# First attention of a float32 network: the engines' orders written out across batches, value products in halves of 256 queries, weights folded in other banks and at other times

## The diff under test

The loops over quarters are replaced by one list for each engine, in which `x_0` to `x_3` are the batches i to i-3 and each entry names one batch's step. A value product of 512 queries is issued as two of 256 (`meet`, half 0 and 1), which need not stand next to each other; the fold of a layer has four steps on TensorE, three for the takers. `EARLY` is 4: layers 0 to 3 are folded through two banks of `s_ps` in iterations 0 and 1, before the first second scores, with the copies on ScalarE; layers 4 and 5 go through `f_ps` slots in iterations 8 to 10 with the copies on VectorE. The gained W1 and the folded W1 have SBUF tensors of their own; the folded `mvo` has two places each for the early layers. The other seven batches' tokens are turned at one place of iteration 0 (`turn_others`), all after the first steps of layer 2. A projection signals each of its two products alone; the stacked parts have one semaphore for each of three buffers; GpSimd and SyncE have new orders too.

```diff
-        def stages(body):
-            for s in range(B + 3):
-                body(s, known(s), known(s - 1), known(s - 2), known(s - 3))
+        def bodies(body):
+            for i in range(B + 3):
+                body(*(known(i - k) for k in range(4)))
+        def folds(n, layer):
+            return n == (0 if layer < EARLY else B - 1)
...
# TensorE
-            def pv(b, q):
+            def meet(n, q, half):
...
+                lo = N // 2 * half
                 for c in range(4):
-                    last = pe.matmul(pv_ps[32 * c:32 * c + 32, :], va[:, b % 3, kt, 4 * j + c, :], pt[:, (QUADS * b + q) % 3, c, :],
-                                     start=(kt == 0), stop=(kt == T - 1), skip_group_check=True)
+                    last = pe.matmul(pv_ps[32 * c:32 * c + 32, lo:lo + N // 2], va[:, n % 3, kt, 4 * j + c, :], pt[:, (QUADS * n + q) % 3, c, lo:lo + N // 2],
+                                     start=(kt == 0 and half == 0), stop=(kt == T - 1), skip_group_check=True)
+            def fold(n, i):
+                layer, part = i // 4, i % 4
...
+                f = s_ps[:, 0:2] if layer < EARLY else f_ps[:, where["fold", layer, kind]]
...
-            def body(s, a, n, b, past):
...
+            def body(x_0, x_1, x_2, x_3):
+                project(x_0, 0); project(x_0, 1); second(x_2, 1); first(x_2, 31); meet(x_3, 15, 0); first(x_1, 0); second(x_2, 2)
+                meet(x_3, 15, 1); fold(x_3, 18); transposed_maxima(x_2, 1); second(x_2, 3); meet(x_2, 0, 0); fold(x_1, 11)
+                first(x_1, 1); project(x_0, 2); project(x_0, 3); second(x_2, 4); first(x_1, 2); fold(x_1, 12); meet(x_2, 0, 1)
+                fold(x_0, 0); out(x_3, 3); fold(x_3, 19); fold(x_3, 20); fold(x_3, 21); fold(x_3, 22); fold(x_3, 23); second(x_2, 5)
+                fold(x_0, 1); first(x_1, 3); second(x_2, 6); first(x_1, 4); meet(x_2, 1, 0); second(x_2, 7); values(x_0)
+                first(x_1, 5); meet(x_2, 1, 1); second(x_2, 8); first(x_1, 6); meet(x_2, 2, 0); second(x_2, 9); fold(x_0, 2)
+                first(x_1, 7); meet(x_2, 2, 1); first(x_1, 8); second(x_2, 10); meet(x_2, 3, 0); meet(x_2, 3, 1); second(x_2, 11)
+                first(x_1, 9); out(x_2, 0); fold(x_0, 3); second(x_2, 12); first(x_1, 10); meet(x_2, 4, 0); second(x_2, 13)
+                fold(x_0, 4); first(x_1, 11); fold(x_0, 5); meet(x_2, 4, 1); first(x_1, 12); second(x_2, 14); fold(x_0, 6)
+                meet(x_2, 5, 0); meet(x_2, 5, 1); first(x_1, 13); second(x_2, 15); meet(x_2, 6, 0); first(x_1, 14); second(x_2, 16)
+                fold(x_0, 7); meet(x_2, 6, 1); first(x_1, 15); second(x_2, 17); meet(x_2, 7, 0); meet(x_2, 7, 1); first(x_1, 16)
+                second(x_2, 18); fold(x_1, 13); first(x_1, 17); meet(x_2, 8, 0); second(x_2, 19); out(x_2, 1); second(x_2, 20)
+                first(x_1, 18); meet(x_2, 8, 1); transposed_maxima(x_1, 0); second(x_2, 21); fold(x_0, 8); first(x_1, 19)
+                fold(x_0, 9); turn_others(x_0); meet(x_2, 9, 0); second(x_2, 22); fold(x_0, 10); first(x_1, 20); meet(x_2, 9, 1)
+                second(x_2, 23); fold(x_1, 14); first(x_1, 21); meet(x_2, 10, 0); second(x_2, 24); first(x_1, 22); meet(x_2, 10, 1)
+                second(x_2, 25); first(x_1, 23); meet(x_2, 11, 0); second(x_2, 26); first(x_1, 24); meet(x_2, 11, 1); second(x_2, 27)
+                first(x_1, 25); fold(x_2, 17); second(x_2, 28); first(x_1, 26); meet(x_2, 12, 0); meet(x_2, 12, 1); second(x_2, 29)
+                fold(x_1, 15); first(x_1, 27); meet(x_2, 13, 0); fold(x_1, 16); meet(x_2, 13, 1); second(x_2, 30); first(x_1, 28)
+                meet(x_2, 14, 0); second(x_2, 31); first(x_1, 29); meet(x_2, 14, 1); out(x_2, 2); second(x_1, 0); first(x_1, 30)
...
# VectorE
+            def body(x_0, x_1, x_2, x_3):
+                products(x_0, 0, 1); maxima(x_2, 31); maxima(x_1, 0); negate(x_2, 1); maxima(x_1, 1); products(x_0, 2, 3)
+                maxima(x_1, 2); output(x_3, 3); take_late(x_3, 2); gain_late(x_3, 1); take_late(x_3, 3); take_late(x_3, 4)
+                take_late(x_3, 5); maxima(x_1, 3, 4, 5, 6, 7, 8, 9); output(x_2, 0); normalise_others(x_0)
+                maxima(x_1, 10, 11, 12, 13, 14, 15, 16, 17); output(x_2, 1); maxima(x_1, 18); negate(x_1, 0); maxima(x_1, 19, 20, 21)
+                take_late(x_2, 1); maxima(x_1, 22); gain_late(x_2, 0); maxima(x_1, 23, 24, 25, 26, 27); take_late(x_1, 0)
+                maxima(x_1, 28, 29); output(x_2, 2); maxima(x_1, 30)
...
# ScalarE
+            def body(x_0, x_1, x_2, x_3):
+                exponentials(x_2, 3, 4); take(x_3, 3); exponentials(x_2, 5, 6, 7, 8, 9, 10, 11, 12, 13, 14, 15); gain_early(x_0, 0)
+                take_early(x_0, 0); take_early(x_0, 1); take_early(x_0, 2); gain_early(x_0, 1); pass_on(x_0, 0); take_early(x_0, 3)
+                take_early(x_0, 4); take_early(x_0, 5); take_early(x_0, 6); copy_values(x_0)
+                exponentials(x_2, 16, 17, 18, 19, 20, 21); pass_on(x_0, 1); take(x_2, 0)
+                exponentials(x_2, 22, 23, 24, 25, 26, 27, 28, 29, 30, 31, 32, 33, 34, 35); take(x_2, 1); exponentials(x_2, 36)
+                take_early(x_1, 9); exponentials(x_2, 37, 38); gain_early(x_1, 3); take_early(x_1, 10); exponentials(x_2, 39)
+                take_early(x_0, 7); exponentials(x_2, 40); gain_early(x_0, 2); exponentials(x_2, 41, 42, 43, 44, 45, 46, 47)
+                copy_others(x_0); exponentials(x_2, 48); take_early(x_1, 11); exponentials(x_2, 49); take_early(x_0, 8)
+                exponentials(x_2, 50, 51, 52, 53, 54); take(x_2, 2); exponentials(x_2, 55, 56); pass_on(x_0, 2)
+                exponentials(x_2, 57, 58, 59); pass_on(x_1, 3); exponentials(x_2, 60, 61, 62, 63); exponentials(x_1, 0, 1, 2)
...
# GpSimd
+            def body(x_0, x_1, x_2, x_3):
+                cut_maxima(x_2, 1); cut_sums(x_0, 0); cut_sums(x_0, 1); cut_maxima(x_1, 0); add_tokens(x_2)
```

More of the change, by code:

```diff
@@ L87 @@
 GROUPS_LN = ((0, 1), (1, 4), (4, 8))
[L88 to L92, removed]
+OTHERS = range(1, B)
+EARLY = 4
 def global_attention_part(nc, x_dram, w_dram, rope_dram, ident_dram, X, sum_dram, parts_dram, maxes_dram, d):
@@ L170, in global_attention_part @@
         parts_out = [tally(f"{n}_parts_out", 16) for n in "qk"]
-        stacked = tally("stacked", 16 * 4 * len(TERMS))
+        stacked = [tally(f"stacked_{k}", 16 * 4 * len(TERMS)) for k in range(3)]
         f_ready = tally("f_ready", 32)
@@ L215, in _, with store_late, send_parts, stack @@
             sp.wait_ge(ks_set, 1)
+            def store_late(n, i):
+                layer = EARLY + i
+                if not folds(n, layer):
+                    return
+                sp.wait_ge(late_taken.sem, late_taken.at(i, 3))
+                sp.dma_start(d["mvo"][layer].rearrange("p h c -> p (h c)"), folded_vo[layer]).then_inc(late_stored.sem, 16)
+                sp.dma_start(d["w1c"][layer], folded_1[:, layer % 2]).then_inc(late_stored.sem, 16)
+            def send_parts(n, i):
+                if n is None:
+                    return
+                sp.wait_ge(full_ready.sem, full_ready.at(n, 6 * i + 6))
+                sp.dma_start(parts_dram[n, :, i], parts[:, i]).then_inc(parts_out[i].sem, 16)
+            def stack(n, i):
+                if n is None:
+                    return
+                if n >= 3:
+                    sp.wait_ge(s_ready.sem, s_ready.at(n - 3, 64))
+                sp.wait_ge(parts_out[i].sem, parts_out[i].at(n, 16))
+                dst = (qs, ks)[i]
+                for z in range(2):
+                    for j, term in enumerate(TERMS):
+                        at = 64 * z + GD * j
+                        src = parts_dram[n, :, i, term[i]].rearrange("(hp z d) n -> z d hp n", z=2, d=GD)
+                        sp.dma_start(dst[at:at + GD, n % 3], src[z]).then_inc(stacked[n % 3].sem, 16)
             def send_maxima(n, h):
+                if n is None:
+                    return
                 sp.wait_ge(cut_done.sem, cut_done.at(n, 5 * h + 5))
@@ L264, in _ @@
+            bodies(body)
             sp.wait_ge(stored.sem, stored.at(B - 1, 16))
-            sp.wait_ge(early_stored.sem, early_stored.at(len(EARLY) - 1, 32))
-            sp.wait_ge(later_stored.sem, later_stored.at(len(LATER) - 1, 32))
+            for k in range(2):
+                sp.wait_ge(early_stored[k].sem, early_stored[k].at(EARLY // 2 - 1, 32))
+            sp.wait_ge(late_stored.sem, late_stored.per)
         @block.tensor
@@ L288, in turn_tokens, with project, values @@
                 last.then_inc(lt_ready.sem, 1)
-            def project(a, side):
-                if (a, side) == (0, 0):
+            def project(n, i):
+                if n is None:
+                    return
+                if n == 0 and i == 0:
                     pe.wait_ge(consts, 32)
[L293 to L301, removed]
+                if i == 0:
+                    pe.wait_ge(x_done.sem, x_done.at(n, 1))
+                side, z = i // 2, i % 2
+                if z == 0:
```

(118 more changed lines are left out.)

375 lines of the change are left out of this document (121 added, 254 removed).

## The program it belongs to

```python
xn = layernorm(x)
out = x + attention(xn, Wq, Wk, Wv) + ffn_stack(xn, ...)

def attention(x, Wq, Wk, Wv):              # the part that the change touches
    q, k, v = (heads(x @ W.T) for W in (Wq, Wk, Wv))      # 16 heads of 8 channels
    q = q * cos + rotate_half_interleaved(q) * sin        # k alike
    attn = softmax(q @ k^T * 8 ** -0.5)                   # 512 x 512 for each head
    return attn @ v

def ffn_stack(x, ...):                     # 6 layers, untouched, but their weights are folded in the first part
    for i in range(6):
        x = attn_layer(shift_tokens(x), Wqkv[i], q_scale[i], k_scale[i], Wo[i]) + x
        x = ffn_layer(shift_tokens(x), ln_g[i], ln_b[i], W1[i], b1[i], W2[i], b2[i]) + x
    return x
```

## Baseline

| | |
|---|---|
| time, median of 3 runs (lowest to highest) | 3578.46 us (3573.63 to 3988.01) |
| the profiled execution's own time; its span | 3566.42 us; 3564.6 us |
| mean granted TensorE clock, share of full speed | 0.982 |
| TensorE busy (whole span) | 3361.7 us, 94% |
| VectorE busy | 2840.3 us, 80% |
| ScalarE busy | 1985.2 us, 56% |
| GpSimd busy | 2161.7 us, 61% |
| maxima of a batch taken by VectorE | 32 of 128x1024 |
| last addition of a batch's tokens (GpSimd, L671) | starts at 512.5 us |
| first instruction of the layers on VectorE (L1071) | starts at 522.20 us |

### Its profile

One profiled execution on the slowest core, in us unless ns is written; L12 is line 12 of the kernel. 1 busy time (PEld: TensorE's weight loads), 2 busy tenths in 40 slices (PEclk: granted clock), 3 DMA queues, 4 the chain that ended last, 5 costly groups with the idle time before them and its releaser, 6 DMA issues. The chain is left out here.

```text
span 3564.6 us, 75684 instructions
## 1 busy us (share of the span) xinstructions
PE 3361.7 (94%) x30012; PEld 1679.6 (47%) x30012; DVE 2840.3 (80%) x3289; ACT 1985.2 (56%) x2782; POOL 2161.7 (61%) x1534
## 2 busy tenths in 40 slices
PE   5888877899999999999999999999999999999996
PEld 3222223455555555555555555555555555555543
DVE  6788848888878888888888887888888888888862
ACT  2577763456565555555565655555555656565542
POOL 3223207676767676667767676767676676767650
PEclk7899999999999999999999999999999999999998
DMA  6222123323333332333233333323332333332221
GB/s 215 69 57 62 35 85 85 78 65 72 79 71 79 75 74 68 84 82 81 66 73 81 72 79 75 72 66 84 84 79 66 78 78 71 79 76 70 69 51 48
DMA packets 178254, 270.38 MB, mean 76 GB/s; under 512 B 42480, under 2 KB 67184, under 8 KB 176240
## 3 DMA queue, kind: packets, MB, share of 16 engines
q1 hardware_dynamic: 174160, 251.10, 29.1%
q10 hardware_dynamic: 3744, 14.43, 1.1%
HBM read 44.49 MB, written 19.55 MB: 18 GB/s over the span
## 5 line engine op out<-in xcount | busy, mean ns | idle before, releaser
L1082 DVE SCALAR_TENSOR_TENSOR ly_prod<-ly_pj_ps,ly_few,ly_tables 128x1024 f32<-128x1024 f32 x768 | 954.2, 1264 | 201.3 <-ACT ly_sq L1212 196.9
L1212 ACT ACTIVATE ly_sq<-ly_pj_ps 128x512 f32<-128x512 f32 x768 | 458.8, 598 | 701.1 <-PE ly_pj_ps L919 569.5
L919 PE MATMUL ly_pj_ps<-ly_xs,ly_wqk 128*128 128x512 f32 x1536 | 788.2, 615 | 38.9 <-DVE ly_prod L1082 21.6
L1317 POOL TENSOR_TENSOR ly_sx<-ly_sx,ly_smax 128x1024 f32<-128x1024 f32 x192 | 365.1, 1902 | 613.5 <-DVE ly_smax L1122 613.5
L1000 PE MATMUL ly_to_ps<-ly_u,ly_mvo 128*128 128x512 f32 x1536 | 701.1, 595 | 0.1
L1243 ACT COPY ly_u<-ly_pair_ps 128x1024 f32<-128x1024 f32 x384 | 374.2, 1014 | 236.1 <-PE ly_pair_ps L988 231.7
L1329 POOL TENSOR_TENSOR ly_sx<-ly_sx,ly_rsum 128x1024 f32<-128x1024 f32 x192 | 365.3, 1903 | 189.8 <-DVE ly_rsum L1130 189.8
L919 PEld LDWEIGHTS ly_pj_ps<-ly_xs,ly_wqk 128*128 128x128 f32 x1536 | 268.3, 191 | 405.3 <-issue 316.0
L1000 PEld LDWEIGHTS ly_to_ps<-ly_u,ly_mvo 128*128 128x128 f32 x1536 | 280.8, 190 | 299.6 <-issue 299.6
L988 PE MATMUL ly_pair_ps<-ly_pt,ly_xt 32*128 32x512 f32 x3072 | 386.1, 617 | 12.6 <-ACT ly_u L1243 4.2
L968 PEld LDWEIGHTS ly_pair_ps<-ly_kbd,ly_qp 128*32 128x32 f32 x12288 | 325.7, 110 | 153.4 <-issue 74.6
(11 more groups left out here) (112 smaller groups left out, 4240.4 us busy)
## 6 DMA issues: line engine op xcount, KB each, us to landing
ly_qp<-ly_qr SPq DMA_DIRECT2D x768, 128.0 KB, 2.3
ly_kbd<-ly_kr SPq DMA_DIRECT2D x1536, 64.0 KB, 2.0
ga_parts_dram<-ga_parts SPq DMA_DIRECT2D x16, 384.0 KB, 2.3
ga_qs<-ga_parts_dram SPq DMA_DIRECT2D x96, 64.0 KB
ga_ks<-ga_parts_dram SPq DMA_DIRECT2D x96, 64.0 KB
ly_wqk<-in_wqk SPq DMA_DIRECT2D x24, 256.0 KB, 3.6
ly_mvo<-mvo_dram SPq DMA_DIRECT2D x6, 1024.0 KB, 5.9
mvo_dram<-ga_pt ACTq DMA_DIRECT2D x4, 1024.0 KB, 4.0
```

The lines of the kernel that those rows point to most:

```text
L919: pe.matmul(pj_ps[:, j % 2, :], wqk[:, g, j % TILES, :], xs[:, n % 2, WIN:], start=True, stop=True).then_inc(proj_ready.sem, 1)
L1082: dve.scalar_tensor_tensor(prod[:, k], pj_ps[:, j % 2, :].unsqueeze(1).to_broadcast([P, 2, N]), gains[:, n // B, k:k + 1], tables[:, table ...
L1212: act.activation(sq[:, k, :], pj_ps[:, j % 2, :], ACT.Square).then_inc(sq_done.sem, 1)
L1317: pool.tensor_tensor(sx[:, g % 2], sx[:, g % 2], smax[:, g % 2].unsqueeze(3).to_broadcast([P, T, 4, SPAN]), ALU.subtract).then_inc(s_less. ...
```

## A guess before measuring

The prediction took lockstep between engines, none saturated, to bound the first attention's full pipeline. It summed -32 (period), -5 (draining) and +8 (late folds) to -29 us, from 3578.5 to about 3549 us, range 3522 to 3574 us.

## On the chip

New time over old: 0.9869, so faster.

| | before | after |
|---|---|---|
| time, median (lowest to highest) | 3577.12 us (3573.63 to 3988.01) | 3529.51 us (3526.1 to 3530.68) |
| ratio after / before, 95% interval | | 0.9869 (0.9849 to 0.9888) |
| the profiled execution's own time; its span | 3566.42; 3564.6 us | 3529.84; 3528.0 us |
| TensorE busy | 3361.7 us, 94% | 3380.7 us, 96% |
| VectorE busy | 2840.3 us | 2837.5 us |

The kernel became 1.3% faster (interval 1.1% to 1.5%), some 47 us; the one disturbed run of 3988.01 us is left out of the ratio. The busy time of VectorE, ScalarE and GpSimd is the same within 3 us; TensorE's grew by 19 us.

The account below looks back on a forecast made before the run.

Parts of the forecast that it names:

- lockstep: First attention, full pipeline: ScalarE waits for second scores (53.3 of 200 us), these for exponentials (21.5 us), sharing TensorE's queue.
- a period of 45.5 us: Full pipeline: period put between 42.4 us of work and today's 50.8; about 6 full stages gain 32 us.
- I charge nothing for the halves: Value products on TensorE: halves double products and weight loads, but cost goes by columns (0.133 us for 512, 0.031 for 128).
- the term of 5 us: Draining, 400 to 500 us: ScalarE at 79.33, 64 exponentials a batch of 0.54 us each, some 5 us to gain.
- The 8 us charged for the tail: After the last exponentials: most of layers 4 and 5 is folded there instead of beside them, costing 8 us.
- stays as it is, give or take 8 us: Filling: no net change within 8 us; other tokens are turned later, but folds no longer hold slots.
- The way to the other side: Lists wait for a DMA or GpSimd every batch, holding all engines: period 53 us, late folds 8 us, about 3600 us.

Follow-up runs that it names:

- the slower profile of the old order: Kernel before with each value product issued as two of 256 queries, side by side at the old place; profiled execution 3574.68 us, median 3576.12 us, ratio 1.0013.

## Looking back

### Why the prediction was right in kind and too small

The prediction said 3549 us with a range of 3522 to 3574 us; measured were 3529.51 us, within the range. The direction and the main mechanism were right; the gain was about 47 us where 29 were forecast. In what follows the pipeline over the batches has three stretches: the filling (to the first maxima of batch 0), the full stretch (to those of batch 7) and the draining (to the last exponential); the tail is what lies between that and the layers. The early folds are the weight folds of layers 0 to 3, the late ones those of layers 4 and 5.

**Main cause of the measured gain: a shorter period of the full pipeline.** It was 51.46 us a batch and is 46.0 us; over the stretch from batch 0's maxima to batch 7's this is 34.2 us. The prediction read it as a lockstep: TensorE's one queue holds both kinds of scores and an undivided group of value products, so VectorE and ScalarE wait in turn while no engine is full. It forecast a period of 45.5 us and 32 us in all. That step stands, but the 45.5 us was chosen between the engines' work (42.4 us) and the old period, not worked out, so that it came within 0.5 us was in part luck. What it left open was which part of the change does it. Cutting the products in two and leaving the halves side by side did nothing (period 51.56 us, ratio 1.0013). Putting the two halves on either side of a pair of first and a pair of second scores, in the old order, gave a period of 47.52 us and 0.9932. The new order with undivided products gave 48.79 us and 0.9951. Both together give 46.0 us and 0.9869. So the halves pay by the place they make between them, and the order pays by itself and adds 1.5 us a batch to them; the two savings (3.9 and 2.7 us) overlap by 1.1 us. With an undivided group in the queue the second scores waited 21.5 us of 200 for exponentials in the old order and 21.5 us in the new; with halves apart none in the old order and 4.2 us in the new. The Trainium skill says of matmuls in "TensorE: Matmul & The Clock Gate", section "The mechanism", that they are "strict FIFO, no reordering"; the timelines agree: in the kernel before, a pair of second scores whose bank came free at about 257.4 us (estimate) was issued at 257.94 us, only after the group of value products in front of it.

**"I charge nothing for the halves": wrong, and small beside the rest.** A record of 512 columns (a product leaves two) took 0.133 us of TensorE and one of 128 columns in the layers 0.031 us, from which the step took cost to go by columns. Side by side it does (0.067 us for 256 columns). Apart, with other matmuls after each half, it was 0.080 us in the old order and 84.7 / 1112 = 0.076 us in the new. A batch has 256 such records, so by these rows the halves cost 256 x (0.076 - 0.067) = 2.3 us a batch; but a record's end overlaps the next group, and TensorE's whole busy time in the full stretch grew by less: 295.8 us before, 296.0 with the new order and undivided products, 306.0 after, about 1.5 us for each of its 7 batches. These 10.2 us are about half of the 19 us by which TensorE's busy time grew; 6.4 lie in the filling, where the mean granted clock was 0.73 instead of 0.77, 2.3 behind the full stretch and 0.1 in the layers. With TensorE busy 95 us of 100 this is probably part of what sets the period now; no run shows it.

**The draining: the term of 5 us was mis-sized, it measured 10.3.** The prediction took ScalarE's share in the draining window for what was to be gained and held that the late folds cost little there. They cost the whole 10 us: with them moved back beside the exponentials the draining was 63.63 us, with them after it 53.46. The halves have a part in it too: with the late folds behind the exponentials but undivided products it was 59.66 us, and with halves apart in the old order, folds beside them, 62.91. **The 8 us charged for the tail** measured 7.3. The two belong together: the late folds cost 10 us beside the exponentials and 12 us behind them, and moving them behind was worth nothing that the times show (0.989 with them beside, 0.9869 with them behind).

**The filling: "stays as it is, give or take 8 us" is within what was measured, and the runs cannot size it.** It was 89.26 us after against 94.32 and 86.79 us in two profiles of the old order, so 5.1 us less or 2.5 us more. Places of their own for the early folds' results, in the old order, made the whole kernel faster by about 5 us (0.9987, 0.9978 to 0.9997), though the filling of its profile was no shorter (93.93 us); other banks for them alone gave 1.0005. The prediction named the banks and passed over the places. It also rested on the profiled execution of before, 3566.42 us, about 11 us faster than the median, so the wait for a store of the fold, 4.06 us in the other profile, was not in its rows. How the places save their 5 us stays open: the wait left, another of 7.52 us for a transfer took its place in the one profile, and the saving showed up later.

**The way to the other side**, an entry of the lists that waits for a transfer or for GpSimd in every batch, did not happen: no wait of an engine for a transfer or for GpSimd is among the waits from 200 to 400 us.

By terms, against the slower profile of the old order: -34.2 where -32 were forecast, -10.3 for -5, +7.3 for +8, -5.1 for 0, and -2.6 in the layers, whose stretch varies by that much from profile to profile. The first three, which agree in both profiles of the old order within 1 us each, make -37.2 where -29 were forecast, and the 8 us between them are mostly the draining. The other 10 us of the 47 are not settled: about 5 go with the places, and the rest is of the size by which the old kernel's own median moved (3577.12, 3572.41 and 3573.73 us in three sets of runs).

### What to carry to other kernels

When no engine is over 85% busy and two others wait for TensorE in turn, look at the longest thing in TensorE's queue between two links of the chain that feeds them. Here cutting it paid only when the feeding work was put between the pieces, 3.9 us a batch of 16 groups; the cut left side by side was worth nothing, and each piece put apart cost a little more than its share. Work that held the queue of the engine that feeds the rest cost 10 us beside the chain and 12 us after it, so moving such work is to be tried, not assumed.

### What the runs showed of the hardware

Four value products of 256 columns on four column strips took 0.57 us from their start to the next matmul's when other work followed, and 1.00 us for two such groups in a row: 0.14 us more for a group of 512 columns when its halves stand apart. The rows of such products count some of this twice: they rose by 2.3 us a batch, TensorE's busy time by 1.5. Doubling the weight loads (PEld 22.10 to 30.48 us of 100) did not move the period by more than 0.1 us.

The granted clock was 0.50, the lower level of 1.2 GHz, from 80 to 100 us in the profiles before and after, and 1.00 once the pipeline was full. The same two matmuls of a fold took 1.12 us at a granted clock of 1.00 and 2.07 us at 0.50, right after an idle stretch of 3.52 us. Two profiles of one order differed by 7.5 us in the filling alone, so a difference of a few us there is not to be read from one profile.
